# Softmax row sums moved off the value product: V alone as weights, two heads in the two halves of one bank

### Which function is being tuned?

```python
q, k = rope(x @ Wq), rope(x @ Wk)                  # v = x @ Wv; k and v repeated for 4 heads
scores = (q @ k.T + alibi) / sqrt(64)
scores = 30 * tanh(scores / 30)                    # then causal mask
probs = softmax(scores, axis=-1)
ctx = probs @ v
x = x + layernorm(ctx.reshape(N, S, 2048) @ Wo + bo)   # x above was layernorm(x)
x = x + layernorm(moe(layernorm(x)))               # 8 experts, top 2, and a shared one
```

### Which lines change?

V is used without the column of ones, so a value product has 64 output partitions; a unit now holds both heads of a pair for the same keys, and their products go to partitions 0 to 63 and 64 to 127 of one bank, one head after the other. The row sums are added up in SBUF over the units of a chunk: GpSimd adds those of the first chunk (`sum0`) and of the four full units of the second (`sumf`), VectorE adds the diagonal units of the second to it (`sum1`). Once per chunk and head TensorE multiplies a 128 by 64 tile of ones by that sum, which gives the row sums in both halves of another bank; VectorE takes the reciprocal straight from there. There are five PR buffers instead of four, and ScalarE's tanh waits for the sum that read a buffer too. The context buffer CX is double, and the places of the output projections, the query projections and the copies in the order of work move. V is stored to DRAM and loaded from there for each group, and the output bias is loaded once and added in the first additions.

The diff, cut to its core (hunk heads and blank lines are left out):

```diff
 def unit_pieces(u):
-    def diagonal(hh, c):
-        return [(hh, 4 * c, CH * c, CH, 0), (hh, 4 * c + 3, CH * c + 384, 128, CH),
-                (hh, 4 * c + 1, CH * c + 128, 384, CH + 128)]
-    def rest(c):
-        return [(hh, 4 * c + 2, CH * c + 256, 256, 256 * hh) for hh in range(2)]
-    def full(hh, t):
-        return [(hh, t, CH, CH, 0), (hh, t + 1, CH, CH, CH)]
-    return [diagonal(0, 0), diagonal(1, 0), rest(0), full(0, 0), full(0, 2), diagonal(0, 1),
-            full(1, 0), full(1, 2), diagonal(1, 1), rest(1)][u]
+    def both(t, s0, w, col, apart):
+        return [(hh, t, s0, w, col + apart * hh) for hh in range(2)]
+    def diagonal(c):
+        t, s0 = 4 * c, CH * c
+        return [both(t, s0, CH, 0, CH),
+                both(t + 1, s0 + 128, 384, 0, CH) + both(t + 3, s0 + 384, 128, 384, CH),
+                both(t + 2, s0 + 256, 256, 0, 256)]
+    return (diagonal(0) + [both(t, CH, CH, 0, CH) for t in range(4)] + diagonal(1))[u]
...
-NP = 4
+NP = 5
...
+POOL_SUMS, DVE_SUMS = 7, 4
+SUMMED = {0: 2, 1: 3, 2: 4, 3: 5, 4: 5, 5: 6, 6: 7, 7: 1, 8: 3, 9: 4}
...
+        CTX, SUM = PS[:, 4, :], PS[:, 5, :]
...
+        def by_head(u, a=0, z=CH):
+            return PR[:, u % NP, :].rearrange("p (h s) -> p h s", h=2)[:, :, a:z]
+        def summed(n, u):
+            p, v = divmod(u, PU)
+            if v < 7:
+                return pool_summed, POOL_SUMS * (2 * n + p) + SUMMED[v]
+            return dve_summed, DVE_SUMS * (2 * n + p) + SUMMED[v]
...
+            def store_values(b):
+                half = slice(HB * b, HB * (b + 1))
+                sp.wait_ge(v_ready, HB * (b + 1))
+                sp.dma_start(v_dram[:, half], V[:, half]).then_inc(v_stored[b], 16)
             def load_values(g, b):
-                sp.dma_start(VS[b][:, DH:DH + S].rearrange("p (t w) -> p t w", w=2 * DH)[:, :, 0:DH],
-                             V[:, HB * b:HB * (b + 1), bass.ds(g, 1), :].squeeze(2)).then_inc(vs_in[b], 16)
+                sp.dma_start(VS[b][:], v_dram[:, HB * b:HB * (b + 1), bass.ds(g, 1), :].squeeze(2)).then_inc(vs_in[b], 16)
...
-                        pe.wait_ge(sums_read, m)
                         pe.wait_ge(ctx_read, m)
-                started = {0: v not in (0, 3), 1: v not in (1, 6)}
-                pieces = unit_pieces(v)
-                for hh, t, s0, w, col in pieces:
-                    at = 2 * DH * t + DH * (1 - hh)
-                    mm = pe.matmul(PV[:, hh, s0 % CH:s0 % CH + w], VS[b][:, at:at + P], PR[:, u % NP, col:col + w],
-                                   start=not started[hh], stop=v in CHUNK_END, skip_group_check=True)
-                    started[hh] = True
+                for hh, t, s0, w, col in unit_pieces(v):
+                    mm = pe.matmul(CTX[DH * hh:DH * (hh + 1), s0 % CH:s0 % CH + w], VS[b][:, t, :],
+                                   PR[:, u % NP, col:col + w], start=v in CHUNK_START, stop=v in CHUNK_END,
+                                   skip_group_check=True)
                 mm.then_inc(pv_done, 1)
+            def row_sums(n, p, c):
+                m = 4 * n + 2 * p + c
+                if c == 0:
+                    pe.wait_ge(pool_summed, POOL_SUMS * (2 * n + p) + SUMMED[2])
+                else:
+                    pe.wait_ge(dve_summed, DVE_SUMS * (2 * n + p + 1))
+                if not isinstance(m, int) or m >= 1:
+                    pe.wait_ge(sums_read, m)
+                acc = (sum0, sum1)[c]
+                for hh in range(2):
+                    mm = pe.matmul(SUM[DH * hh:DH * (hh + 1), :], ones[:], acc[:, hh, :], start=True, stop=True,
+                                   skip_group_check=True)
+                mm.then_inc(sums_done, 1)
...
-                if more and p == 0 and v in (3, 5):
-                    if b == B - 1 and v == 3:
+                projections = NPROJ + 2 * n + 2 + (2 if more and p == 1 else 0)
+                if v == 0 and before and not hoisted:
+                    row_sums(n - (p == 0), 1 - p, 1)
+                if v == 1 and before:
+                    if b == 0 and p == 1:
+                        pe.wait_ge(wo_ready, g + 1)
+                    project_out(m - 2, 1 - p, projections)
+                if v == 3:
+                    row_sums(n, p, 0)
+                if v == (3 if hoisted else 4) and before:
+                    project_out(m - 1, 1 - p, projections)
+                if more and p == 0 and v in (6, 8):
+                    if b == B - 1 and v == 6:
                         pe.wait_ge(wq_ready, g + 2)
                     if before:
                         pe.wait_ge(y_added, m)
-                    queries(n + 1, (b + 1) % B, v // 5)
-                projections = NPROJ + 2 * n + 2
-                if more:
-                    projections += 2 if p == 1 or v > 5 else 0
-                if v == 2 and before:
-                    project_out(m - 1, 1 - p, projections)
+                    queries(n + 1, (b + 1) % B, v // 8)
...
-                if v == 9:
-                    if b == 0 and p == 0:
-                        pe.wait_ge(wo_ready, g + 1)
-                    project_out(m, p, projections, (1, 0) if hoisted else (0, 1))
+                if v == 9 and not more:
+                    row_sums(n, p, 1)
+                if v == 9 and hoisted:
+                    project_out(m, p, projections, (1, 0))
...
                 if not isinstance(U, int) or U >= NP:
                     act.wait_ge(pv_done, U - NP + 1)
+                    act.wait_ge(*(summed(n, u - NP) if u >= NP else summed(n - 1, u - NP + NU)))
+                else:
+                    act.wait_ge(v_stored[U == 4], 16)
...
-                for h in range(2):
-                    head = slice(DH * h, DH * (h + 1))
-                    copied = act.copy(CX[head], PV[head, h, :])
-                copied.then_inc(ctx_read, 1)
+                    act.wait_ge(ks1_stored, 16)
+                act.copy(CX[:, c % 2, :], CTX).then_inc(ctx_read, 1)
...
+            def masked(n, u):
+                wait_apart(pool, exp_done, NU * n + u + 1, pool_passed)
+                spots = [by_head(u, 0, P)]
+                if u % PU in CHUNK_END:
+                    spots = [PR[:, u % NP, 0:CH].rearrange("p (h s) -> p h s", h=2)[:, :, 0:P]]
+                elif u % PU in (1, 8):
+                    spots.append(by_head(u, 3 * P, CH))
+                for spot in spots:
+                    done = pool.affine_select(out=spot, in_=spot, compare_op=ALU.is_ge, fill=0.0, base=0,
+                                              pattern=[[0, 2], [1, P]], channel_multiplier=-1)
+                done.then_inc(mask_done, 1)
+            def summed_add(k, done, out, a, b):
+                if k is not None:
+                    wait_apart(pool, pool_summed, done + k, pool_passed)
+                pool.tensor_tensor(out, a, b, ALU.add).then_inc(pool_summed, 1)
+            def first_chunk_sums(n, p):
+                u, m, done = PU * p, 4 * n + 2 * p, POOL_SUMS * (2 * n + p)
+                wait_apart(pool, mask_done, masked_count(n, u + 2), pool_passed)
+                if not isinstance(m, int) or m >= 2:
+                    wait_apart(pool, sums_done, m - 1, pool_passed)
+                else:
+                    pool.wait_ge(v_stored[1], 16)
+                pool.tensor_copy(sum0[:, :, 0:P], by_head(u, 0, P)).then_inc(pool_summed, 1)
+                summed_add(None, done, sum0[:, :, P:CH], by_head(u, P, CH), by_head(u + 1, 0, CH - P))
+                summed_add(2, done, sum0[:, :, 3 * P:CH], sum0[:, :, 3 * P:CH], by_head(u + 1, 3 * P, CH))
+                summed_add(3, done, sum0[:, :, 2 * P:CH], sum0[:, :, 2 * P:CH],
+                           PR[:, (u + 2) % NP, 0:CH].rearrange("p (h s) -> p h s", h=2))
+            def full_sums(n, u):
+                p, v = divmod(u, PU)
+                done = POOL_SUMS * (2 * n + p)
+                wait_apart(pool, exp_done, NU * n + u + 1, pool_passed)
+                if v == 4:
+                    if not isinstance(n, int) or n >= 1 or p == 1:
+                        wait_apart(pool, dve_summed, DVE_SUMS * (2 * n + p - 1) + SUMMED[7], pool_passed)
+                    summed_add(None, done, sumf[:], by_head(u - 1), by_head(u))
+                else:
+                    summed_add(v, done, sumf[:], sumf[:], by_head(u))
             def body(g, first=False, last=False):
                 for b in range(B):
                     n = 2 * g + b
                     for u in range(NU):
                         p, v = divmod(u, PU)
-                        if v not in MASKED:
-                            continue
-                        wait_apart(pool, exp_done, NU * n + u + 1, pool_passed)
-                        if v in CHUNK_END:
-                            spots = [PR[:, u % NP, 0:CH].rearrange("p (a s) -> p a s", a=2)[:, :, 0:P]]
-                        else:
-                            spots = [PR[:, u % NP, 0:P].unsqueeze(1),
```

(149 more changed lines are left out.)

15 lines of the change are left out of this document (6 added, 9 removed).

### What did one profiled run look like?

How to read it: one execution, slowest core, us unless ns; L and a number is a source line. 1 busy time by engine, 2 the same in 40 slices (tenths; PEclk the granted TensorE clock), 3 DMA queues, 4 the chain that set the end, 5 groups by cost and what they waited for, 6 DMA issues and landing times.

```text
span 1385.3 us, 19011 instructions
## 1 busy us (share of the span) xinstructions
PE 1336.6 (96%) x6192; PEld 996.2 (72%) x6192; DVE 934.6 (67%) x1250; ACT 820.1 (59%) x1040; POOL 213.0 (15%) x391
## 2 busy tenths in 40 slices
PE   6999999999999999999999999999977899999997
PEld 4766777677777767677776677777655787888886
DVE  7665868677586866758686675868696856555554
ACT  5367676666767666576766667676772544233333
POOL 2431111111210111111111112111231430000000
PEclk9999999999999999999999999999997999999998
DMA  8774242322524233252323315232410210000000
GB/s 190 201 223 99 57 105 46 85 64 66 115 48 96 45 84 72 58 124 47 87 45 84 80 50 129 45 76 46 107 54 17 76 57 1 16 0 15 0 15 15
DMA packets 58147, 98.41 MB, mean 71 GB/s; under 512 B 25417, under 2 KB 33865, under 8 KB 57961
## 3 DMA queue, kind: packets, MB, share of 16 engines
q1 hardware_dynamic: 58107, 97.91, 29.0%
HBM read 32.66 MB, written 10.62 MB: 31 GB/s over the span
## 4 chain that ended last, share of the span: by engine, by line
PE 85%; DVE 8%; ACT 2%; DMA 2%; issue 2%; POOL 1%; DVEq 0%; SPq 0%; ACTq 0%
PE PS L561 33%; PE PS L426 26%; PE PS L539 9%; PE PS L538 9%; PE PS L666 6%; DVE EO L1145 2%; DMA ks_scratch<-ST 1%; PE PS L653 1%; DVE stats L1038 1%; DVE yacc L1161 1%; POOL ST L965 1%; DMA X<-in_x 0%; DVE EO L1148 0%; DVE EO L1139 0%; DVE yacc L1315 0%
## 5 line engine op out<-in xcount | busy, mean ns | idle before, releaser
L561 PE MATMUL PS<-PR,VS 128*128 128x512 f32 (+3 forms) x1536 | 550.5, 487 | 2.3 <-DVEq L1141 1.7
L818 ACT ACTIVATE PR<-PS 128x1024 f32<-128x1024 f32 (+1 forms) x320 | 300.6, 939 | 292.1 <-PE PS L561 288.5
L561 PEld LDWEIGHTS PS<-PR,VS 128*128 128x128 f32 x1536 | 265.3, 190 | 141.9 <-issue 127.1
L538 PE MATMUL PS<-QSa,KKa 128*128 128x512 f32 (+3 forms) x768 | 334.0, 447 | 0.7 <-ACT PR L818 0.6
L841 ACT ACTIVATE PR<-PR 128x1024 f32<-128x1024 f32 (+1 forms) x320 | 308.1, 963 | 0.0
L539 PE MATMUL PS<-QSb,KKb 68*128 68x512 f32 (+3 forms) x768 | 251.5, 348 | 0.0
L986 POOL TENSOR_SCALAR_AFFINE_SELECT PR<-PR 128x256 f32<-128x256 f32 (+1 forms) x320 | 113.6, 372 | 802.3 <-ACT PR L841 802.3
L1145 DVE RECIPROCAL EO<-EO 128x512 f32<-128x512 f32 x64 | 214.3, 3348 | 7.6 <-DVE EO L1139 7.5
L1138 DVE COPY EO<-PS 64x512 f32<-64x512 f32 x64 | 44.4, 693 | 242.5 <-PE PS L561 233.0
L538 PEld LDWEIGHTS PS<-QSa,KKa 128*128 128x128 f32 x768 | 146.1, 190 | 56.2 <-issue 26.9
L539 PEld LDWEIGHTS PS<-QSb,KKb 68*128 68x128 f32 x768 | 146.0, 190 | 53.4 <-issue 26.1
(11 more groups left out here) (125 smaller groups left out, 1665.9 us busy)
## 6 DMA issues: line engine op xcount, KB each, us to landing
QSa<-ST SPq DMA_DIRECT2D x256, 128.0 KB, 2.4
QSb<-ST SPq DMA_DIRECT2D x128, 128.0 KB, 2.4
KKa<-ks_scratch SPq DMA_DIRECT2D x64, 128.0 KB
WFr<-in_wf SPq DMA_DIRECT2D x17, 384.0 KB, 3.2
ks_scratch<-ST SPq DMA_DIRECT2D x6, 1024.0 KB, 4.4
KKb<-ks_scratch SPq DMA_DIRECT2D x32, 128.0 KB
VS<-V SPq DMA_DIRECT2D x16, 256.0 KB, 3.3
X<-in_x SPq DMA_DIRECT2D x4, 512.0 KB, 7.6
```

What stands on the lines that cost most here:

```text
L538: pe.matmul(dst, KKa[b][:, keys], QSa[:, 2 * p + hh, q], start=True, stop=False)
L561: mm = pe.matmul(PV[:, hh, s0 % CH:s0 % CH + w], VS[b][:, at:at + P], PR[:, u % NP, col:col + w], start=not started[hh], stop=v in CHUNK_E ...
L818: act.activation(PR[:, u % NP, 0:w], SC[:, u % 2, 0:w], ACT.Tanh, scale=1.0 / (CAP * DH ** 0.5)).then_inc(tanh_done, 1)
```

### How long did it take before?

| what | before |
|---|---|
| time, median of 3 runs | 1388.82 us (1386.84 to 1390.35) |
| profiled execution, span | 1385.3 us |
| TensorE busy, share of the span | 1336.6 us, 96% |
| VectorE | 934.6 us, 67% |
| ScalarE | 820.1 us, 59% |
| GpSimd | 213.0 us, 15% |
| mean granted TensorE clock | 0.989 |

### What happened to the run time?

Run time went down by 3.2%.

The changed kernel takes 1343.13 us (median, 1342.55 to 1344.7) against 1388.37 us before, a ratio of 0.968 (95% interval 0.967 to 0.970): 45 us less. The profiled execution took 1343.3 us, with a span of 1341.6 us.

The account below looks back on a forecast made before the run. TensorE was taken to bound the attention stage. Overlapping value products would save 137 us and row-sum products cost 55, a net of some 80 us off 1388.37; with a few us of new waits, 1305 us was predicted, range 1215 to 1395.

Parts of the forecast that it names:

- TensorE bounds the attention stage, so what changes there moves the end: Attention stage, 120 to 1090 us: TensorE busy 954.8 of 970 us, so its changes move the end unless another engine takes over.
- The passes of two heads overlap in part, three steps of 0.43 us instead of four, 137 us: Value products: one head's second pass runs beside the other's first, about 4.3 us less per ten-unit round, 137 over 32.
- The alternative of full overlap: Value products: whole pairs run side by side, 248 us less, sums cost 55, giving 1196 us; chance one in ten.
- The row sums' products cost 55 us: TensorE: 128 added products of 512 columns for the row sums, 109 us alone, about 55 where they overlap too.
- These fit, and I expect a few us of new waits: GpSimd, VectorE and ScalarE: their changed work fits the 30 us round; buffers waiting for the sums add a few us.
- The step that let VectorE trade its copies for adds of similar cost: VectorE in the attention rounds: it loses copies and gains adds of similar cost, so its load still fits.

Follow-up runs that it names:

- full width: Changed kernel with value products taking weights of 128 columns and writing all 128 partitions for either head, so nothing overlaps: 1479.61 us, one run.

### Why was the prediction right, and which of its terms were not?

**Main cause of the measured outcome.** Value products of two heads that write different halves of the output partitions run at the same time on TensorE, which bounds the attention stage. With both heads sent to one half, and all else as changed, the kernel took 1552.2 us instead of 1343.1. The account, before to after, in us over 32 rounds of ten units (a group is the value products of one unit, a pair the two heads' products over 512 columns):

| term | us | from |
|---|---|---|
| overlap of two heads | -244 | 70.0 us for two rounds with both heads sent to one half, 54.7 with both halves and the adding up of the sums left out, TensorE full in both: 15.3 times 16 |
| switches between 64 and 128 output partitions | +106 | 0.33 us per group in the timeline, 320 groups; one half against full width (1552.2 and 1479.6 us) gives 0.28, and so 91 |
| products for the row sums | +54 | 64 pairs of 0.85 us |
| TensorE's work alone | -84 | sum; with the adding up left out the kernel took 1306.7 us against 1386.9 before, -80 |
| adding up of the row sums: waits and a lower clock | +36 | what leaving it out gave |
| sum | -48 | measured -45 |

What the fifth buffer, the double context buffer, the moved projections and V's way through DRAM are worth was not tested one by one; the account closes to 3 us without them.

**"TensorE bounds the attention stage, so what changes there moves the end": right.** It was busy for 955 of 970 us there before. With the adding up of the sums left out of the changed kernel it was busy for all of 500 us in the loop.

**"The passes of two heads overlap in part, three steps of 0.43 us instead of four, 137 us": right in size by luck, wrong in mechanism.** Whole pairs run side by side (heads start 0.006 us apart, two steps), worth 244 us; what the prediction put at nothing is the cost of each switch to 64 output partitions and back, some 106 us. The difference, 138 us, equals the forecast by chance. Its own steps give less: ten units hold nine pairs, so 0.43 us for each pair is 124 us over 32 rounds, not 137. The alternative of full overlap, put at 1196 us with one chance in ten, had the right mechanism and lacked the same cost; with it, it comes to 1302, and 1306.7 was measured with the adding up left out. The Trainium skill (TensorEngine Tiling (Array Packing), "When to Use Tiling") names twofold column tiling for 64 output columns; the trace agrees for the streaming, two steps instead of four, but 512-column pairs went from 1.72 to 1.20 us, a factor of 1.4. The Trainium skill (TensorE: Matmul & The Clock Gate, "Measured speedup vs the span model") counts about 4 ns of issue for each tile after the first; in the trace the second head starts 6 ns behind the first, and the 0.33 us per group is not in that model.

**"The row sums' products cost 55 us": right by the timeline.** A pair adds 0.85 us behind the value products, 54 us over 64 chunks. Cutting these products to 8 of 512 columns, with the adding up left out, took only 24 us off (1306.7 to 1282.9 us), because TensorE then began to wait for ScalarE, 16 of 500 us.

**"These fit, and I expect a few us of new waits": the step that failed.** It compared busy times with the round's length and expected a few us; the adding up costs 36. Some 27 of these lie in the loop, where two rounds take 56.4 us against 54.7 with the adding up left out; the rest lies at the two ends of the stage, where the clock is lower too. By the measure of busy time VectorE still fits (85% busy), but its work is not spread evenly: in each first round of a batch row it rotates the next queries, adds the second chunk's sums, inverts and normalises, from 617.5 to 651.2 us with next to no gap. TensorE waited 16 times, up to 4.1 us, for the last add. Without VectorE's adds, but with GpSimd's, the kernel took 1310.6 us, so it is VectorE's adds that are waited for. With these adds moved ahead of most of the rotation it took 1419.1: the wait went over to the reciprocal and the split context, and the granted clock fell to 0.95. That the load of the stretch is at fault, and not the adds' place in it, fits this but is argued: one other order was tried. The step that let VectorE trade its copies for adds of similar cost was mis-sized too: its operations on SBUF stretch beside GpSimd's adds (the split of the context from 0.69 to 1.25 us on average; still 1.25 with VectorE's own adds left out, 0.75 with GpSimd's left out as well). Leaving out GpSimd's adds alone was not tried.

**The time.** 1343 lies in the range of 1215 to 1395 and is 38 us above the 1305 predicted; the 36 us of the adding up are nearly all of that difference. That TensorE's share came out so near (82 us forecast, 84 by the account) is luck, since the two errors in the value products cancel.

### What carries over to other kernels?

Two float32 products of at most 64 output partitions each are worth putting into different halves, side by side in the order of issue; price them at half the streaming time plus about 0.3 us for every group that stands among products of full width, so long groups gain most. When work moves to an engine that has room on average, lay it out over the stretch in which that engine's results are due: TensorE's waits for the adds of a VectorE that is 85% busy, 1.3 us per batch row in the loop and up to 4.1 at the end, came to 22.9 us, the main part of the 36 of 80 us that the adding up took here. Before changing the order in such a queue, look whether it has any gap; here the one new order that was tried only moved the wait, and made it longer. And compare the loop with the whole: the loop got 3.9 us shorter per batch row, 63 us in all, of which 45 arrived, because the first and the last batch row got longer, by 3.7 and 5.4 us, instead of shorter.

### What was not expected of the hardware?

Switching between products of 64 and of 128 output partitions cost 0.28 to 0.33 us per group. VectorE's two-input operations on SBUF took longer beside GpSimd's adds: the split of the context 1.25 us on average instead of 0.69, single ones 2.76. And stalls cost more than their length. Late in the changed kernel's attention stage TensorE waited 3.2 us for ScalarE, until 959.8, and its weight loads for the row sums waited 4.87 us, until 968.9, for adds that stood behind VectorE's layer norm. The granted clock was 0.50, the lower level of 1.2 GHz, from 961.3 to 964.6 and from 968.1 to 974.8, with 9.2 us of busy TensorE in them; at the full clock that is some 4.6 us less (an estimate). In the kernel before the granted clock was 1.00 up to 1036 us, nearly the end of its attention stage. The changed kernel's stretch:

```profile
957.00:975.00 18.00, 11.60 (x37) 4.59 (x34) 17.30 (x41) 13.06 (x16) 4.68 (x8) 0.72 0.00 1
```
